# Recurrence of a fused attention and RWKV kernel: small products in row pairs, r*k on GpSimd, and the side work in another order

**Profiler page.** The page is one execution under the profiler, slowest core; times in us unless marked ns, Lnnn a source line. Parts: engine busy times, 40 slices in busy tenths (PEclk is TensorE's granted clock), DMA queues, the critical chain, the costliest instruction groups (busy, mean ns, idle before and its releaser), DMA issues. The chain is left out here.

```text
span 4186.3 us, 71343 instructions
## 1 busy us (share of the span) xinstructions
PE 3717.9 (89%) x21636; PEld 2881.0 (69%) x21636; DVE 2995.5 (72%) x6732; ACT 2059.3 (49%) x5384; POOL 1732.2 (41%) x1210
## 2 busy tenths in 40 slices
PE   5999999589999986999999678999999999999976
PEld 4877777477777765999999555666666666666633
DVE  5777777488888865655655258878787878788872
ACT  5777777477777765545554312333333333333322
POOL 2444444144444440000000136666666666666652
PEclk9999999799999998999999899999999999999988
DMA  3444443344444433001001201000000000000000
GB/s 112 106 105 105 105 110 95 114 116 115 120 126 112 115 93 118 30 30 45 30 30 35 106 14 29 23 23 24 23 22 20 23 24 24 24 24 24 23 18 15
DMA packets 146612, 256.58 MB, mean 61 GB/s; under 512 B 27185, under 2 KB 32049, under 8 KB 145425
## 3 DMA queue, kind: packets, MB, share of 16 engines
q1 hardware_dynamic: 146448, 254.49, 22.1%
HBM read 107.62 MB, written 33.55 MB: 34 GB/s over the span
## 5 line engine op out<-in xcount | busy, mean ns | idle before, releaser
L1204 POOL TENSOR_TENSOR c_S<-c_S,c_rT 128x1024 f32<-128x1024 f32 x256 | 558.0, 2180 | 459.4 <-DVE c_S L1482 418.3
L1482 DVE TENSOR_TENSOR_SCAN c_S<-c_wT,c_s,c_vb 128x256 f32<-128x256 f32 x1024 | 708.7, 734 | 45.0 <-issue 2.7
L1477 DVE TENSOR_TENSOR c_vb<-c_kT,c_vb 128x512 f32<-128x512 f32 x512 | 352.1, 688 | 286.9 <-PE c_vb L1648 255.6
L351 POOL TENSOR_TENSOR x_prob<-x_prob,x_rsums 128x512 f32<-128x512 f32 x256 | 269.5, 1055 | 429.5 <-DVE x_rsums L513 429.5
L351 POOL TENSOR_TENSOR s_prob<-s_prob,s_rsums 128x512 f32<-128x512 f32 x256 | 269.3, 1055 | 415.7 <-DVE s_rsums L513 415.7
L1648 PE MATMUL c_vb<-c_vhl,c_spread 128*128 128x512 f32 x512 | 300.3, 596 | 73.8 <-DVE c_S L1482 60.6
L407 ACT ACTIVATE s_prob<-s_t,s_tmin 128x256 f32<-128x256 f32 x512 | 256.4, 502 | 183.6 <-DVE s_tmin L506 182.3
L407 ACT ACTIVATE x_prob<-x_t,x_tmin 128x256 f32<-128x256 f32 x512 | 256.2, 501 | 181.6 <-DVE x_tmin L506 180.9
L865 PE MATMUL b_ps<-b_ln_high,b_w_high 128*128 128x256 f32 x1024 | 290.8, 284 | 15.0 <-DVE b_ln_low L807 15.0
L866 PE MATMUL b_ps<-b_ln_low,b_w_high 128*128 128x256 f32 x1024 | 290.7, 284 | 0.0
L867 PE MATMUL b_ps<-b_ln_high,b_w_low 128*128 128x256 f32 x1024 | 290.6, 284 | 0.0
(11 more groups left out here) (266 smaller groups left out, 10632.4 us busy)
## 6 DMA issues: line engine op xcount, KB each, us to landing
s_stack<-s_parts_qk SPq DMA_DIRECT2D x384, 128.0 KB, 2.4
x_stack<-x_parts_qk SPq DMA_DIRECT2D x384, 128.0 KB, 2.4
s_x_in<-in_x SPq DMA_DIRECT2D x16, 512.0 KB, 3.5
s_xb<-in_x SPq DMA_DIRECT2D x16, 512.0 KB, 4.0
x<-s_x_out SPq DMA_DIRECT2D x16, 512.0 KB, 4.7
x_enc<-in_ctx SPq DMA_DIRECT2D x16, 512.0 KB, 4.4
x_x_in<-x SPq DMA_DIRECT2D x16, 512.0 KB, 3.7
x_xb<-x SPq DMA_DIRECT2D x16, 512.0 KB, 4.2
```

The lines of the kernel that those rows point to most:

```text
L351: nc.gpsimd.tensor_tensor(prob[:, h % 4, :, :], prob[:, h % 4, :, :], rsums[:, h, :].unsqueeze(2).to_broadcast([P, TC, T]), ALU.mult).then ...
L1204: nc.gpsimd.tensor_tensor(S[:, n % 4, :, 0:T], S[:, n % 4, :, 0:T], rT[:, par, :, :], ALU.mult).then_inc(z_ready, 1)
L1477: nc.vector.tensor_tensor(pair(vb, i), pair(kT[:, par, :, :], i), pair(vb, i), ALU.mult)
L1482: op = nc.vector.tensor_tensor_scan(S[:, n % 4, c, 1:T + 1], wT[:, par, c, :], vb[:, c, :], s0[:, par, c, n:n + 1], ALU.mult, ALU.add)
```

**Starting point.**

- time, median of 3 runs: 4190.3 us (4189.02 to 4199.03)
- the profiled execution's own time: 4188.12 us, span 4186.3 us
- TensorE matmul busy over the span: 3717.9 us (89%)
- VectorE busy: 2995.5 us (72%)
- ScalarE busy: 2059.3 us (49%)
- GpSimd busy: 1732.2 us (41%)
- mean granted TensorE clock: 0.951

**Task.**

```python
xa = _ln(x, ln1_w, ln1_b)
sx = concatenate([state[:, i0 + 1][:, None], xa[:, :-1]], axis=1) - xa
xxx = xa + sx * maa_x
t = tanh(xxx @ maa_w1).reshape(B, L, 5, -1)          # 5 x 32
m = einsum('blfd,fdc->blfc', t, maa_w2)              # 32 -> 512, five times
mw, mk, mv, mr, mg = (m[:, :, j] for j in range(5))
xw = xa + sx * (maa_w + mw)                          # and xk, xv, xr, xg alike
w = time_decay + tanh(xw @ decay_w1) @ decay_w2      # 512 -> 64 -> 512
w = exp(-exp(w))
r, k, v = xr @ Wr.T, xk @ Wk.T, xv @ Wv.T
g = silu(xg @ Wg.T)
def step(s, inp):                                    # 256 steps, state 16 x 16 per head
    a = k_l[..., :, None] * v_l[..., None, :]
    out = einsum('bhs,bhst->bht', r_l, faaaa * a + s)
    return (a + w_l[..., None] * s, out)
y = group_norm(outs) * gn_w + gn_b
x = x + y * g @ Wo.T
xc = _ln(x, ln2_w, ln2_b)
sxc = concatenate([state[:, i0][:, None], xc[:, :-1]], axis=1) - xc
rr = sigmoid((xc + sxc * fmaa_r) @ fWr.T)
kk = square(relu((xc + sxc * fmaa_k) @ fWk.T))
x = x + rr * (kk @ fWv.T)
```

**Patch.**

- The second-stage products of the five mixes (mw, mk, mr, mv, mg) and the decay's second product (dec2) no longer contract over 97, 65 or 64 rows with zeros or ones in most of them. Each contracts over 33 rows (dec2 64) and lies at row 0 or row 64. Two units, one at row 0 and one at row 64, are issued in turns (mk with mw, mv with mr, dec2 with mg).
- tanh of t is written by five ScalarE instructions instead of two, to the rows where the products want it; dec1 and its tanh lie on partitions 64 to 127.
- r*k, done by VectorE on each half of r as it read PSUM, becomes one GpSimd multiply of the copies in SBUF at step 6; ScalarE alone reads r.
- FILLS has another order, and most side operations have another step number (AT, ADD_XA).

```diff
--- before.py
+++ after.py
@@ -922,12 +922,15 @@
     MIX = ("w", "k", "r", "v", "g")
 
 
-    FILLS = {0: (["g1"], ["mw0", "mw1"]), 1: (["mk0", "mk1"], ["y0", "y1"]), 2: (["dec1"], ["mr0", "mr1"]),
-             3: (["k0"], ["dec20", "dec21"]), 4: (["zT0", "zT1"], ["k1"]), 5: (["o0"], ["mv0", "mv1"]),
-             6: (["r0"], ["o1"]), 7: (["r1"], ["mg0", "mg1"]), 8: (["bonus0", "bonus1"], ["xcT0", "xcT1"]),
-             9: (["v0"], []), 10: (["v1"], ["g0"]), 11: (["kk0"], []), 12: (["kk1"], []),
-             13: (["xaT0", "xaT1"], ["rr0"]), 14: (["rr1"], ["kv0"]), 15: (["kv1"], ["t"])}
-    DVE_READS = ("g", "mw", "mk", "mr", "mv", "mg", "o", "r", "v", "kv")
+    FILLS = {0: (["g1", "mw0", "mk0"], ["mw1", "mk1"]), 1: ([], ["y0", "y1"]), 2: ([], ["dec1"]), 3: (["k0"], []), 4: (["k1"], ["zT0", "zT1", "mr0", "mv0"]), 5: (["mr1", "mv1"], ["o0"]), 6: (["o1"], ["r0"]), 7: (["r1"], ["mg0", "dec20"]), 8: (["bonus0"], ["bonus1"]), 9: ([], ["xcT0", "xcT1", "v0"]), 10: (["v1"], ["mg1", "dec21"]), 11: (["kk0"], ["kk1"]), 12: (["rr0"], ["rr1", "xaT0", "xaT1"]), 13: (["g0"], []), 14: (["kv0"], ["kv1"]), 15: ([], ["t"])}
+
+    AT = {"y": 1, "variance": 2, "root": 2, "norm": 2, "gate": 3, "ln2_root": 6, "ln2_norm": 8, "sxc": 8, "scale_k": 10, "scale_r": 11, "add_k": 9, "add_r": 9, "out": 15, "ln1_stats": 11, "ln1_root": 11, "ln1_norm": 12, "sx": 11, "scale_x": 15, "add_x": 12, "rk": 6}
+    ADD_XA = (0, 0, 3, 5, 11)
+
+    TOGETHER = {"mk0": "mw0", "mk1": "mw1", "mv0": "mr0", "mv1": "mr1", "dec20": "mg0", "dec21": "mg1"}
+
+    MIX_AT = {"w": (0, 0), "k": (2 * DM, 0), "v": (2 * DM, 1), "r": (0, 2), "g": (0, 1)}
+    DVE_READS = ("g", "mw", "mk", "mr", "mv", "mg", "o", "v", "kv")
     PART_OF = {"g1": "wkv", "xaT0": "norm", "xaT1": "norm", "t": "norm"}
     PART_OF.update({n + i: "back" for n in ("y", "zT", "o", "xcT", "kk", "rr", "kv") for i in "01"})
 
@@ -952,8 +955,8 @@
         sx = sb("sx", P, KC, T)
         xmix = sb("xmix", P, 2, KC, T)
         x_in = xmix[:, 0, :, :].rearrange("p (t a) n -> p t (a n)", t=TC)
-        tT = sb("tT", P, 2, T)
-        decT = sb("decT", DD, T)
+        tT = sb("tT", P, 3, T)
+        decT = sb("decT", P, T)
 
         wT = sb("wT", P, 2, KC, T)
         kT, rT = sb("kT", P, 2, KC, T), sb("rT", P, 2, KC, T)
@@ -991,8 +994,8 @@
         centre = sb("centre", P, P)
         perm = sb("perm", P, 2, P)
         centred = sb("centred", P, 2, P)
-        mix2 = sb("mix2", P, NMIX, C)
-        w = {**w, **{n: sb(n, P, *shape) for n, shape in WEIGHTS_C.items()}}
+        mix2 = sb("mix2", P, 3, C)
+        w = {**w, **{n: sb(n, P, *shape) for n, shape in WEIGHTS_C.items() if n != "decay_w2"}}
 
         acc = ctx.enter_context(nc.psum_tensor("c_acc", [P, KC, T], F32))
         vb = ctx.enter_context(nc.psum_tensor("c_vb", [P, KC, T], F32))
...
@@ -1086,20 +1088,20 @@
                 load_s0(0, 0)
 
                 def load_weight(n):
-                    rows = d[n].shape[0]
-                    dst = g2T[:, :, :, :].rearrange("p a (c b) n -> p (a c) (b n)", b=2) if n == "Wv" else w[n][0:rows]
+                    dst = mix2[DD:2 * DD, 2, :] if n == "decay_w2" else w[n][0:P]
+                    if n == "Wv":
+                        dst = g2T[:, :, :, :].rearrange("p a (c b) n -> p (a c) (b n)", b=2)
                     sp.dma_start(dst, d[n]).then_inc(weights_loaded[n], 16)
 
                 load_weight("maa_w1")
                 sp.wait_ge(zeros_ready, 1)
                 for j in range(NMIX):
-                    place = DM * j if j < 3 else DM * (j - 3)
-                    sp.dma_start(mix2[place:place + DM, j, :],
+                    row, place = MIX_AT["wkvrg"[j]]
+                    sp.dma_start(mix2[row:row + DM, place, :],
                                  d["maa_w2"][DM * j % P:DM * j % P + DM, DM * j // P, :]).then_inc(mix2_loaded, 16)
                     at = COL_AT["maa_" + "wkvrg"[j]]
-                    ones = 3 * DM if j < 3 else 2 * DM
                     for c in range(KC):
-                        sp.dma_start(mix2[ones:ones + 1, j, c * P:(c + 1) * P],
+                        sp.dma_start(mix2[row + DM:row + DM + 1, place, c * P:(c + 1) * P],
                                      d["cols"][:, at + c:at + c + 1].rearrange("p o -> o p"),
                                      allow_slow_non_contiguous=True).then_inc(mix2_loaded, 16)
                 for n in WEIGHTS_C:
@@ -1177,22 +1179,22 @@
                                             ALU.mult).then_inc(zn_ready, 1)
 
                 def back(k, n, other):
-                    if n == 2:
+                    if n == AT["norm"]:
                         group_norm(k)
-                    if n == 3:
+                    if n == AT["gate"]:
                         pool.wait_ge(emptied["act"], units.emptied(k + 2, "zT1"))
                         nc.gpsimd.tensor_tensor(zT[:, :, :], zT[:, :, :], g2T[:, other, :, :], ALU.mult).then_inc(g_used, 1)
-                    if n == 6:
+                    if n == AT["ln2_root"]:
                         inverse_deviation("ln2", k)
-                    if n == 8:
+                    if n == AT["sxc"]:
                         pool.wait_ge(emptied["act"], units.emptied(k + 2, "xcT1"))
                         nc.gpsimd.tensor_tensor(sxc[:, :, :], xcT[:, :, 0:T], xcT[:, :, 1:T + 1],
                                                 ALU.subtract).then_inc(sxc_ready, 1)
-                    for at, x, done in ((9, xk2, 1), (10, xr2, 2)):
+                    for at, x, done in ((AT["add_k"], xk2, 1), (AT["add_r"], xr2, 2)):
                         if n == at:
                             pool.wait_ge(scaled2, 2 * k - 2 + done)
                             nc.gpsimd.tensor_tensor(x[:, :, :], x[:, :, :], xcT[:, :, 1:T + 1], ALU.add).then_inc(mixed2, 1)
-                    if n == 15:
+                    if n == AT["out"]:
                         pool.wait_ge(gated_ready, k)
                         nc.gpsimd.tensor_tensor(x5[:, :, :], x5[:, :, :], by_token(rrt), ALU.add).then_inc(out_ready, 1)
 
@@ -1205,16 +1207,22 @@
                                                     ALU.mult).then_inc(z_ready, 1)
                         if "back" in parts:
                             back(k, n, 1 - par)
-                        if "front" in parts and n in (0, 1, 4, 5, 7):
-                            add_xa(k, MIX[(0, 1, 4, 5, 7).index(n)])
+                        if n == AT["rk"] and "front" in parts:
+                            pool.wait_ge(emptied["act"], units.emptied(k + 2, "r1"))
+                            nc.gpsimd.tensor_tensor(rkT[:, :, :], rT[:, 1 - par, :, :], kT[:, 1 - par, :, :],
+                                                    ALU.mult).then_inc(rk_ready, 1)
+                        if "front" in parts:
+                            for name, at in zip(MIX, ADD_XA):
+                                if n == at:
+                                    add_xa(k, name)
                         if "norm" in parts:
-                            if n == 11:
+                            if n == AT["ln1_root"]:
                                 inverse_deviation("ln1", k + 3)
-                            if n == 12:
+                            if n == AT["sx"]:
                                 pool.wait_ge(emptied["act"], units.emptied(k + 2, "xaT1"))
                                 nc.gpsimd.tensor_tensor(sx[:, :, :], xaT[:, :, 0:T], xaT[:, :, 1:T + 1],
                                                         ALU.subtract).then_inc(sx_ready, 1)
-                            if n == 13:
+                            if n == AT["add_x"]:
                                 pool.wait_ge(xxx_scaled, k + 3)
                                 nc.gpsimd.tensor_tensor(xmix[:, 0, :, :], xmix[:, 0, :, :], xaT[:, :, 1:T + 1],
                                                         ALU.add).then_inc(xxx_ready, 1)
@@ -1293,10 +1301,13 @@
                             nc.scalar.copy(xaT[:, :, 0], state1[:, :])
                         affine(name, xaT, 1, "rln1_w", "rln1_b").then_inc(done, 1)
                     elif what == "t":
-                        nc.scalar.activation(tT[0:3 * DM, 0, :], unit(name)[0:3 * DM, 0:T], ACT.Tanh)
-                        nc.scalar.activation(tT[0:2 * DM, 1, :], unit(name)[0:2 * DM, T:2 * T], ACT.Tanh).then_inc(done, 1)
+                        for j, n in enumerate("wkvrg"):
+                            row, place = MIX_AT[n]
+                            op = nc.scalar.activation(tT[row:row + DM, place, :], channels(name)[DM * j % P:DM * j % P + DM, DM * j // P, :],
+                                                      ACT.Tanh)
+                        op.then_inc(done, 1)
                     elif name == "dec1":
-                        nc.scalar.activation(decT[:, :], unit(name)[0:DD, 0:T], ACT.Tanh).then_inc(done, 1)
+                        nc.scalar.activation(decT[DD:2 * DD, :], unit(name)[DD:2 * DD, 0:T], ACT.Tanh).then_inc(done, 1)
```

(92 more changed lines are left out.)

**Outcome.** Change in run time: -0.34%.

The changed kernel takes 4182.2 us (median of 12 runs, 4173.3 to 4187.8) against 4195.7 us for the kernel before, timed beside it. The ratio is 0.9966, with a 95% interval of 0.9956 to 0.9976: 13.5 us faster, where 70 were forecast and 4172 was the upper end of the range.

The account below looks back on a forecast made before the run. TensorE was taken to bound the kernel. Row pairs 4.0 us plus removed stalls 1 us, 5.0 us x 15 bodies, gave 75 us, less 5 for fill and drain: 70 us faster, 4120 us, range 4070 to 4172.

Parts of the forecast that it names:

- Row pairs save 4.0 us of TensorE's work a body: Mix and dec2 products: eight weight loads hold a pair 1.06 us instead of 1.73; six pairs a body give 4.0 us.
- A microsecond of TensorE's work is a microsecond of time, since TensorE is the limit: Recurrence bodies: TensorE, busy 98.3 of 105.3 us, bounds the kernel, so the 4.0 us saved count fully as time.
- The new order removes 1 us of stalls a body net and costs 5 us in the first and last bodies: TensorE's waits: removed stalls net of new ones bring 1 us a body; longer fill and drain bodies cost some 5 us.
- r*k to GpSimd frees about 2 us of VectorE in front of TensorE's stalls: VectorE loses two r*k reads of 0.58 us and drains, about 2 us; GpSimd gains a multiply of about 2.2 us.
- The strongest way to the other side: Row pairs run serially, saving nothing, and TensorE waits 2 us more a body: 30 us slower, 4220 us; slower had chance 0.07.
- Two dangers: Group norm's chain and two back-to-back mix additions: VectorE or GpSimd could make TensorE wait 2 us more a body.

**Why the forecast was too fast: a saving taken as time, and an order priced as a gain.**

The main cause, with its numbers: the change took 3.8 us of work off TensorE in a steady body (96.1 to 92.3 us, counted at full clock) and 0.4 us of idle time, but TensorE now loses 2.0 us more to the half clock (2.45 to 4.45). A body got 2.2 us shorter (105.7 to 103.6) where 5.0 were forecast, 24 us over eleven bodies. In the profiled executions 11.8 us of that were lost again in the first body with a recurrence, which took 105.0 us and not 93.2.

**Row pairs save 4.0 us of TensorE's work a body: right.** This was worked out from the state sums, whose column groups overlap, and from the rate of weight loads. The work of a body fell by 3.8 us. Eight records of a pair take 1.07 us. The Trainium skill says of the mechanism that products in different row groups run at the same time ("TensorE: Matmul & The Clock Gate", Part 3: Packing small matmuls); the trace agrees, with starts 0.01 us apart.

**A microsecond of TensorE's work is a microsecond of time, since TensorE is the limit: the step that failed.** With the row pairs alone undone, the products issued in the same turns over 97, 65 and 64 rows, the kernel took 4217.5 us, 35 us more than with them (4182.2), where 60 were forecast. A body is 2.4 us shorter with the pairs (103.6 against 106.0) for 5.1 us less work. Even the 35 us are more than the pairs are worth against the old products, since those were not issued in turns: at full rows the turns of mg and dec2 cost 1.35 us of work a body, and no run undid them alone. The busy share was an average over two stretches with different limits. The opening of a body, from the product t (the first stage of the mixes) to the first product of k, lasts 26.4 us without the pairs and 25.9 with them, though two of the six pairs lie in it: they bring 0.5 us where 1.3 were forecast. The four pairs in the rest bring 2.0 of 2.7. In the opening TensorE waits for a PSUM bank to be emptied, ahead of y (the recurrence's output times a constant matrix, the first step of its norm), for a scan and for a product of GpSimd one after another, and what it saves turns into waiting or into time at half clock. Two runs show the exchange. With six idle products, which nobody reads, keeping it busy through its wait of 2.83 us for a bank, the clock stayed up and TensorE waited 1.99, 0.95 and 1.07 us at later units. With the mw/mk pairs back in their old places in the order that wait fell to 0.34 us, and others of 2.21 and 2.33 us came. The opening lasted 25.5 and 25.4 us.

**The clock was left out of the sum.** The granted clock over 400 us of recurrence fell from 0.97 to 0.95, and the 2.0 us a body more that are lost to it are half of what the pairs save. In one body TensorE ran 10 us at 1.2 GHz behind the 2.83 us of waiting, and sixteen records of y took 3.75 us and not 2.05. Holding the clock up with the idle products, which are added work, made the kernel 20 us faster (4162.4 us, ratio 0.9925, interval 0.9909 to 0.9942): 1.0 us a body, though 4.0 us a body less were lost to the clock. So the clock explains 20 us of the miss for certain, and the rest of the slow stretch lay under waits that came anyway. With full rows the same wait, 2.82 us, did not bring the clock down; the next one, of 1.98 us, did, and the loss was 1.6 us a body. Between these two kernels, the one with the shorter products lost more clock around nearly the same waits. The Trainium skill describes such a loss for bursts of products with longer waits, on DMA, between them ("TensorE: Matmul & The Clock Gate", HAM oscillation: the burst after such a wait starts at the half clock). The trace shows it here for the wait of 2.83 us in the changed kernel and not for the one of 2.82 us with full rows.

**The new order removes 1 us of stalls a body net and costs 5 us in the first and last bodies: too favourable in both.** The old stalls did go: of 2.81 us ahead of a broadcast, 1.58 ahead of a transpose, and the 1.48 ahead of y became 0.82. In their place came 2.83 for a bank and 1.48 for r*k on GpSimd; idle time fell from 7.2 to 6.8 us a body. Without the pairs, the order and r*k on GpSimd leave the steady body as it was (106.0 against 105.7): an opening 2.9 us longer, though two mix units moved out of it, and a rest 2.6 us shorter. That kernel is 22 us slower than the one before, and almost none of it lies in the steady bodies: its first body took 107.9 us, and what follows the eleven steady ones 386.9 us against 379.5 before. In the changed kernel these are 105.0 and 382.2 us. The first body has a wait of 6.3 us for ScalarE's queue ahead of the transposes of the next norm, which the old order does not have there. How much the first body costs is uncertain: it ran at a clock of 0.79 in the changed kernel and 0.86 in the kernel before, and a kernel in the old order with 1 us less of VectorE's work took 99.4 us for it, at 0.79. Against these two the changed kernel loses 11.8 and 5.6 us there, and 2.8 us more at the end, where the forecast had 5 us for all.

**r*k to GpSimd frees about 2 us of VectorE in front of TensorE's stalls: right that the move pays, wrong on what it frees.** With r*k back on VectorE the kernel took 4201.2 us, 19 us more than 4182.2, and the broadcasts' waits for VectorE's scans grew from 3.9 to 11.9 us in 420, against 1.48 us a body that TensorE waits for GpSimd's multiply. The move was the better choice in this order. But VectorE is busy 85.0 us a body after the change and 84.9 before: the two reads went, and small operations of the norms took longer. If the parts simply add, the order alone then costs up to some 41 us (22 and 19); no run had the order alone.

**The strongest way to the other side**, named as the pairs running one after the other and the order making TensorE wait 2 us more a body, did not happen. The pairs run together, and the idle time did not rise, with the pairs (6.8 us) or without them (7.0, against 7.2 before). Two dangers were named there. The norm's variance with 1 us of its reduction left out (on top of the idle products) took 4161.4 us against 4162.4, and with the second of the two back-to-back additions on GpSimd a step later 4183.0 against 4182.2: neither holds the opening. GpSimd's own part of the group norm was not tested.

**What stays open** is which dependence sets the opening's length. Six idle products, another place for the pairs, less work on VectorE and an earlier product on GpSimd each leave it between 25.4 and 25.7 us. It may be a chain through several engines; no run changed two of its links at once. Open too is how the 22 us divide between the turns at full rows and the order.

**What to carry to other kernels.**

Read the limit for each stretch between two waits on other engines, not for the phase: a busy share of 93% did not mean that saved work is saved time in the opening, where the two pairs brought 0.5 us of the 1.3 expected. When products between waits get shorter, look at the granted clock behind each wait, and try the cheap test of a few idle products into a free bank ahead of the wait; if that makes the kernel faster, the half clock behind the wait costs time. Moving the wait by another order is no sure remedy: here it came back at later units, and the kernel took 4171.7 us where the idle products gave 4162.4. When an order is changed, read the first and the last body as well as the steady one, for here the first alone took back between a quarter and a half of what eleven steady bodies gained. When one part of a change is undone to price it, read TensorE's work in that kernel too: it may not be what it was before.

**What the hardware showed that was not expected.**

- Behind a wait of 2.83 us TensorE ran at 1.2 GHz for 10 us where mixes over 33 rows stood on both sides of it. The same wait, 2.82 us, between products over 97 rows left it at 2.4 GHz, until 1.98 us of waiting came 3.7 us later. Whether the rows or the length of the products made the difference was not tested.
- Work that nobody reads made the kernel faster: 2.75 us of idle products a body, 20 us off the time. A further 1.3 us a body at another wait cost 10 us.
- The time at half clock is not all lost: with 4.0 us a body less of it a body was 1.0 us shorter.
- Products over 64 and 65 rows that were issued in turns held TensorE 2.41 us per eight records, where eight records of one unit in a row held it 1.54 or 1.93. Over 33 and 64 rows at rows 0 and 64 the same turns took 1.07 us.
